# Channel attention with the pair's images at partitions 0 and 64, and its stages a step apart

### What does this kernel compute?

```python
qkv = h @ qkv_w.T + qkv_b                       # h: (64 images, 49 tokens, 256)
q, k, v = (qkv[..., 0, :], qkv[..., 1, :], qkv[..., 2, :])
scale = np.float32(1.0 / np.sqrt(L // H))       # 1 / sqrt(49)
w = jax.nn.softmax(jnp.einsum('ncq,nck->nqk', q, k * scale), axis=2)
a = jnp.einsum('nqk,nck->ncq', w, v)
```

### Which lines change?

The queries and keys of the pair's two images are written to partitions 0 to 63 and 64 to 112 of one tile, and a score is a product over the 49 rows of its image. The query weights carry -scale, so that the row's minimum is the bias of Exp. All biases, those of the values too, enter as a matmul of a row of biases. Turn is two steps behind the projection and attending three; values and results share a PSUM tile with two buffers, and the values have a 50th column that holds WS, so that the attending product also yields the row sums. VectorE copies values and scaled results to SBUF, and GpSimd splits both. The steps are written out one after another, without a loop. GpSimd also clears the semaphores of the stage before. The diff, cut to its core (the removed lines, which stand above, are left out):

```diff
...
+V_SLOTS = 3
...
+BOTH = SLOT + TOK
...
+            handle = ctx.enter_context(nc.semaphore(name))
+            keep["used_up"].append(handle)
+            return handle
...
+        bias_raw = sb("qkv_b_raw", [33, 3 * D])
+        bias_hi = sb("qkv_b_hi", [33, 3 * D], F16)
+        bias_rows = sb("qkv_bias_rows", [P, 3 * D], F16)
...
+        qk_pair = sb("qk_pair", [P, 2, 2, 2 * D], F16)
+        lowest = sb("lowest", [P, 2, DC])
...
+        et_pair = sb("exps_t_pair", [P, 2, 2, 2, DC, D], F16)
+        v_raw = sb("v_raw", [P, 2, DC, 2, TOK])
+        v_pair = sb("v_pair", [P, V_SLOTS, 2, DC, 2, TOK + 1], F16)
+        inv = sb("inv_sums", [P, 2, DC * 2])
+        a_raw = sb("attended_raw", [P, 2, DC * 2, TOK])
...
+        ps_qk = psum("ps_qk", [P, 2, 512])
+        ps_va = psum("ps_v_and_attended", [P, 2, 512])
...
+
+        cleared, loaded = sem("queue_cleared"), sem("qkv_loaded")
+        w_hi, bias_zeroed, bias_hi_made, w_lo, prep_g = sem("qkv_w_hi"), sem("qkv_bias_zeroed"), sem("qkv_bias_hi"), sem("qkv_w_lo"), sem("qkv_prep_g")
+        projected, qk_hi, qk_split = sem("projected_qk"), sem("qk_hi"), sem("qk_split")
+        scored, lowest_found, exps_made = sem("scored"), sem("lowest_found"), sem("exps_made")
...
+        va_made, inv_made, va_taken = sem("v_and_attended_made"), sem("inv_made"), sem("v_and_attended_taken")
+        v_hi, v_split = sem("v_hi"), sem("v_split")
+        a_hi, a_split = sem("a_hi"), sem("a_split")
...
+        def attended_in(j):
+            return ps_va[:, j % 2, D:D + DC * 2 * (TOK + 1)].rearrange("p (b t) -> p b t", t=TOK + 1)
+
+        def pair_at(j, lag):
+            p = j - lag
+            return p if 0 <= p < PAIRS else None
+
+        STEPS = range(PAIRS + 4)
...
+            sp.dma_start(bias_raw[0:1, :], d["qkv0_b"]).then_inc(loaded, 16)
+            sp.dma_start(bias_raw[32:33, :], d["qkv0_b"]).then_inc(loaded, 16)
+            sp.wait_ge(prep_g, 5)
...
+            pool.memset(v_pair[:, :, :, :, :, TOK:TOK + 1].rearrange("p s a m i t -> p (s a m i) t"), 0.0).then_inc(prep_g, 1)
+            pool.memset(zeros[:, :], 0.0).then_inc(prep_g, 1)
+            pool.wait_ge(prep_g, 4)
...
+            for slot in range(V_SLOTS):
+                pool.memset(v_pair[:, slot, HI, :, :, TOK:TOK + 1].rearrange("p m i t -> p (m i) t"), WS).then_inc(prep_g, 1)
+
+            for handle in keep["used_up"]:
+                pool.sem_clear(handle)
+
+            for j in STEPS:
+                p = pair_at(j, 1)
+                if p is not None:
+                    slot = p % V_SLOTS
+                    pool.wait_ge(va_taken, p + 1)
+                    if p >= V_SLOTS:
+                        pool.wait_ge(va_made, p - V_SLOTS + 4)
+                    pool.tensor_copy(v_pair[:, slot, HI, :, :, 0:TOK].rearrange("p m i t -> p (m i) t"),
+                                     v_raw[:, p % 2, :, :, :].rearrange("p m i t -> p (m i) t")).then_inc(v_hi, 1)
+                    pool.wait_ge(v_hi, p + 1)
+                    pool.tensor_tensor(v_pair[:, slot, LO, :, :, 0:TOK].rearrange("p m i t -> p (m i) t"),
+                                       v_raw[:, p % 2, :, :, :].rearrange("p m i t -> p (m i) t"),
+                                       v_pair[:, slot, HI, :, :, 0:TOK].rearrange("p m i t -> p (m i) t"), ALU.subtract).then_inc(v_split, 1)
+                p = pair_at(j, 4)
+                if p is not None:
+                    pool.wait_ge(va_taken, j)
+                    cols = slice(p * PT, (p + 1) * PT)
+                    a = a_raw[:, (j - 1) % 2, :, :].rearrange("p (m i) t -> p m (i t)", i=2)
+                    pool.tensor_copy(attended_t[:, HI, :, cols], a).then_inc(a_hi, 1)
+                    pool.wait_ge(a_hi, p + 1)
+                    pool.tensor_tensor(attended_t[:, LO, :, cols], a, attended_t[:, HI, :, cols], ALU.subtract).then_inc(a_split, 1)
...
+            act.wait_ge(loaded, 48)
+            for part, factor in ((slice(0, D), -scale * WS), (slice(D, 3 * D), WS)):
+                act.activation(w_pair[:, HI, :, part], w_raw[:, :, part], ACT.Copy, scale=factor).then_inc(w_hi, 1)
+            act.wait_ge(bias_zeroed, 1)
+            for part, factor in ((slice(0, D), -scale * WS), (slice(D, 3 * D), WS)):
+                act.activation(bias_rows[0:1, part], bias_raw[0:1, part], ACT.Copy, scale=factor).then_inc(bias_hi_made, 1)
+                act.activation(bias_hi[32:33, part], bias_raw[32:33, part], ACT.Copy, scale=factor).then_inc(bias_hi_made, 1)
+
+            def qk_hi_(p):
+                act.wait_ge(projected, p + 1)
+                if p >= 2:
...
+                act.activation(qk_pair[0:BOTH, p % 2, HI, :], ps_qk[0:BOTH, p % 2, :], ACT.Copy, scale=1.0 / WS).then_inc(qk_hi, 1)
+
+            def exp(p, i):
+                act.wait_ge(lowest_found, 2 * p + i + 1)
+                if p >= 1:
+                    act.wait_ge(turned, 2 * p - 1 + i)
+                for m in range(DC):
+                    act.activation(exps[:, i, m, :], ps_s[:, i, m, :], ACT.Exp, bias=lowest[:, i, m:m + 1], scale=-1.0).then_inc(exps_made, 1)
+
+            def et_hi_(p, i):
+                act.wait_ge(turned, 2 * p + i + 1)
+                if p >= 2:
+                    act.wait_ge(va_made, p + 2)
+                act.activation(et_pair[:, p % 2, i, HI, :, :], ps_e[:, i, :, :], ACT.Copy).then_inc(et_hi, 1)
+
+            for j in STEPS:
+                p = pair_at(j, 2)
+                if p is not None:
+                    exp(p, 0)
+                    exp(p, 1)
+                if pair_at(j, 0) is not None:
+                    qk_hi_(j)
+                if p is not None:
+                    et_hi_(p, 0)
+                    et_hi_(p, 1)
...
+            dve.memset(bias_rows[:, :], 0.0).then_inc(bias_zeroed, 1)
+            for n, (part, factor) in enumerate(((slice(0, D), -scale * WS), (slice(D, 3 * D), WS))):
+                dve.wait_ge(w_hi, n + 1)
+                dve.scalar_tensor_tensor(w_pair[:, LO, :, part], w_raw[:, :, part], factor, w_pair[:, HI, :, part],
+                                         ALU.mult, ALU.subtract).then_inc(w_lo, 1)
+            for n, (part, factor) in enumerate(((slice(0, D), -scale * WS), (slice(D, 3 * D), WS))):
+                dve.wait_ge(bias_hi_made, 2 * n + 2)
+                dve.scalar_tensor_tensor(bias_rows[32:33, part], bias_raw[32:33, part], factor, bias_hi[32:33, part],
+                                         ALU.mult, ALU.subtract).then_inc(w_lo, 1)
+
+            def qk_lo(p):
...
+                dve.scalar_tensor_tensor(qk_pair[0:BOTH, p % 2, LO, :], ps_qk[0:BOTH, p % 2, :], 1.0 / WS, qk_pair[0:BOTH, p % 2, HI, :],
...
+
+            def find_lowest(p, i):
+                dve.wait_ge(scored, 2 * p + i + 1)
+                dve.tensor_reduce(lowest[:, i, :], ps_s[:, i, :, :], AX.X, ALU.min).then_inc(lowest_found, 1)
+
+            def et_lo(p, i):
+                dve.wait_ge(et_hi, 2 * p + i + 1)
+                dve.tensor_tensor(et_pair[:, p % 2, i, LO, :, :], ps_e[:, i, :, :], et_pair[:, p % 2, i, HI, :, :],
...
+            def take(j):
+                dve.wait_ge(va_made, j + 1)
+                p = pair_at(j, 3)
+                out = None
+                if p is not None:
+                    dve.reciprocal(inv[:, j % 2, :, None], attended_in(j)[:, :, TOK:TOK + 1]).then_inc(inv_made, 1)
+                if pair_at(j, 0) is not None:
+                    if j >= 2:
+                        dve.wait_ge(v_split, j - 1)
+                    out = dve.tensor_copy(v_raw[:, j % 2, :, :, :].rearrange("p m i t -> p (m i t)"), ps_va[:, j % 2, 0:DC * PT])
+                if p is not None:
+                    if p >= 2:
+                        dve.wait_ge(a_split, p - 1)
+                    dve.wait_ge(inv_made, p + 1)
+                    out = dve.tensor_tensor(a_raw[:, j % 2, :, :], attended_in(j)[:, :, 0:TOK],
+                                            inv[:, j % 2, :, None].to_broadcast([P, DC * 2, TOK]), ALU.mult)
+                out.then_inc(va_taken, 1)
+
+            for j in STEPS:
+                p = pair_at(j, 2)
+                if 1 <= j <= PAIRS + 3:
+                    take(j - 1)
+                if pair_at(j, 0) is not None:
+                    qk_lo(j)
+                if p is not None:
+                    et_lo(p, 0)
+                if pair_at(j, 1) is not None:
+                    find_lowest(j - 1, 0)
+                    find_lowest(j - 1, 1)
+                if p is not None:
+                    et_lo(p, 1)
...
+            def queries_and_keys(p):
+                if p >= 2:
+                    pe.wait_ge(qk_split, p - 1)
+                for i, rows in enumerate((SLOT, TOK)):
+                    pe.matmul(ps_qk[i * SLOT:i * SLOT + rows, p % 2, :], ones[:, 0:rows], bias_rows[:, 0:2 * D], start=True, stop=False,
+                              skip_group_check=True)
...
+                    for a, b in ((HI, HI), (HI, LO), (LO, HI)):
```

(214 more changed lines are left out.)

11 lines of the change are left out of this document (removed).

### What did one profiled run look like?

One profiled execution on the slowest core, in us unless ns is written; L12 is line 12 of the kernel. 1 busy time (PEld: TensorE's weight loads), 2 busy tenths in 40 slices (PEclk: granted clock), 3 DMA queues, 4 the chain that ended last, 5 costly groups with the idle time before them and its releaser, 6 DMA issues. The chain is left out here.

```text
span 2143.6 us, 71723 instructions
## 1 busy us (share of the span) xinstructions
PE 1779.1 (83%) x29315; PEld 1135.4 (53%) x29316; DVE 1334.7 (62%) x2918; ACT 1148.8 (54%) x2338; POOL 1005.0 (47%) x707
## 2 busy tenths in 40 slices
PE   5657777630889999329999999999999999999966
PEld 4435555420778889215555555555555555555544
DVE  7958877760454454575666666666665666656668
ACT  3337767320444444235666666666666666666444
POOL 4510000146000000456777777777777777777521
PEclk9869999855899999659999999999999999999979
DMA  3351000102332221321000000000000000000001
GB/s 118 86 234 68 0 0 0 46 27 93 119 118 87 79 78 50 98 63 33 27 3 27 28 3 27 3 27 28 3 28 3 28 26 5 27 3 3 3 16 46
DMA packets 41111, 94.30 MB, mean 44 GB/s; under 512 B 5980, under 2 KB 23648, under 8 KB 38818
## 3 DMA queue, kind: packets, MB, share of 16 engines
q1 hardware_dynamic: 35700, 77.45, 10.5%
q0 software_dynamic: 4736, 12.85, 1.9%
q10 hardware_dynamic: 432, 0.39, 0.1%
HBM read 58.76 MB, written 31.92 MB: 42 GB/s over the span
## 5 line engine op out<-in xcount | busy, mean ns | idle before, releaser
L1670 PE MATMUL ps_kv<-layer_w_pair,pair 128*128 128x512 f16 x2304 | 545.8, 380 | 0.0
L1600 DVE SCALAR_TENSOR_TENSOR kv<-ps_kv,kv_b 128x512 f32<-128x512 f32 x384 | 265.4, 691 | 380.5 <-PE ps_kv L1670 363.5
L1497 POOL TENSOR_TENSOR kv_pair<-kv,kv_pair 128x1024 f16<-128x1024 f32 x192 | 409.7, 2134 | 136.6 <-ACT kv_pair L1538 136.6
L1670 PEld LDWEIGHTS ps_kv<-layer_w_pair,pair 128*128 128x128 f16 x2304 | 209.4, 98 | 226.7 <-issue 0.6
L1538 ACT ACTIVATE kv_pair<-kv 128x1024 f16<-128x1024 f32 x192 | 200.9, 1047 | 128.6 <-DVE kv L1600 128.6
L1508 POOL TENSOR_TENSOR outer_pair<-outer,outer_pair 128x1024 f16<-128x1024 f32 x96 | 204.8, 2134 | 129.2 <-ACT outer_pair L1568 129.2
L1568 ACT ACTIVATE outer_pair<-outer 128x1024 f16<-128x1024 f32 x96 | 101.5, 1057 | 230.4 <-DVE outer L1619 230.4
L130 PE MATMUL ps_q_or_x<-pair,layer_w_pair 128*128 128x392 f16 x1152 | 213.5, 334 | 7.2 <-PEq L1195 7.2
L130 PE MATMUL ps_q_or_x<-y_pair,layer_w_pair 128*128 128x392 f16 x1152 | 209.7, 332 | 1.2 <-DVE state L1627 1.2
L130 PEld LDWEIGHTS ps_q_or_x<-pair,layer_w_pair 128*128 128x128 f16 x1152 | 111.1, 96 | 102.5 <-DVE layer_w_pair L1374 7.6
L130 PEld LDWEIGHTS ps_q_or_x<-y_pair,layer_w_pair 128*128 128x128 f16 x1152 | 113.4, 99 | 90.8 <-issue 6.5
(11 more groups left out here) (255 smaller groups left out, 3244.7 us busy)
## 6 DMA issues: line engine op xcount, KB each, us to landing
queue<-zeros SPq DMA_DIRECT2D x21, 512.0 KB, 5.9
patches<-in_patches_dram SPq DMA_DIRECT2D x25, 384.0 KB, 3.1
layer_w_raw<-in_qkv_w_dram SPq DMA_DIRECT2D x12, 768.0 KB, 4.2
expert_w_raw<-in_in_w_dram SPq DMA_DIRECT2D x8, 1024.0 KB, 4.9
expert_w_raw<-in_out_w_dram SPq DMA_DIRECT2D x8, 1024.0 KB, 7.4
x_tile<-queue SPq DMA_DIRECT2D x28, 256.0 KB, 2.8
answers<-y_tile SPq DMA_DIRECT2D x27, 256.0 KB, 2.2
answers<-zeros SPq DMA_DIRECT2D x8, 512.0 KB, 6.7
```

The costliest lines, as they stand in the source:

```text
L1497: pool.tensor_tensor(kv_pair[:, parity, j, LO], kv[:, j], kv_pair[:, parity, j, HI], ALU.subtract).then_inc(kv_split, 1)
L1600: dve.scalar_tensor_tensor(kv[:, j, p % BATCH, :], ps_kv[:, p % 2, :], 1.0 / WS, kv_b[:, s, :], ALU.mult, ALU.add).then_inc(kv_copied, 1)
L1670: mm = pe.matmul(ps_kv[:, p % 2, :], x, w_qkv[:, b, m, D:3 * D], start=(n == 0), stop=(n == len(terms) - 1))
```

### What were the times without the change?

| what | value |
|---|---|
| time, median of 3 runs | 2145.61 us (2144.24 to 2147.84) |
| profiled execution, its own time | 2145.3 us |
| its span in the trace | 2143.6 us |
| busy in 214 to 268 us (54.00 us), PE / DVE / ACT / POOL | 42.28 / 43.42 / 38.39 / 0.00 us |
| granted TensorE clock in that stretch | 0.96 |

### What was predicted before the run?

Bound before: the circle of projection, query and key split, scores, exps, turn. Breaking it takes a step from 7.38 to 5.1 us: 31 steps give 71 us, less 5, so 2145.6 - 66 = 2080 us, range 2061 to 2114.

### Did it help?

The edit saved 3.9% of the run time.

| what | before | after |
|---|---|---|
| median time | 2144.9 us (2143.0 to 2147.8) | 2061.4 us (2057.4 to 2066.1) |
| ratio, 95% interval | | 0.961 (0.9587 to 0.9634) |
| profiled execution / span in its trace | 2145.3 / 2143.6 us | 2057.4 / 2055.7 us |
| last write of the stage (memset of chan_b's padding) | 387.8 us | 298.8 us |

The profiled execution of after is the quickest of its four, so the spans differ by 87.9 us where the medians differ by 83.6. Channel attention accounts for all of it: it ends 89.0 us earlier, and what follows takes about as long as before.

A forecast was written before the change was run, and what follows sets the result against it.

The forecast's parts named there:

- That no engine was full before and that TensorE waited for the exps: Channel attention step before the change: no engine full, TensorE idle 1.44 us until the exps arrive.
- That half-array matmuls of the two images overlap: Projection and scores on TensorE: half-array matmuls overlap as later 64x64 ones do, 9.4 ns each where columns need about 20.
- halves one after the other: Rival: half-array matmuls run in sequence, TensorE needs 6.7 us, a step 7.6 us with waits, 2157 us; slower 0.06.
- TensorE's work in a step, forecast at 4.6 us: Queries and keys 1.6, turn 0.85, scores 0.7, values 0.65, attending 0.8: 4.6 us a step.
- VectorE, forecast at 4.3 us: VectorE per step: four 128x512 passes at about 0.64 us, a fifth pass, about 1 us for values and results.
- With waits I take 5.1 us: Step after the change: TensorE's 4.6 us plus waits gives 5.1 us, where it was 7.38.
- Two more steps of drain and preparation: Ends of the channel attention stage: two more drain steps and a little preparation cost 5 us of the 71 us gain.
- the mean step of before, 7.38 us: Pair-to-pair step before the change, from first bias matmul at 143.3 us to last at 372.1 us: 31 steps.
- That small work moves to GpSimd: Small work on values and results in each step goes to GpSimd, which was idle; no separate size given.

### Why was the prediction right, and where it fell short?

The main cause: a step of channel attention went from 7.10 us (7.38 in the mean) to 4.73 us because TensorE, which stood idle 1.64 us of each step, no longer waits at all, and its work fell from 5.46 to 4.73 us although it issues more matmuls. The forecast of 2080 us (2061 to 2114) had this mechanism. The measured 2061.4 us lies at the edge of its range, and two of the four executions lie below it (2057.4 and 2060.4 us), so that it fell inside was partly luck.

- That no engine was full before and that TensorE waited for the exps: right. With exps and turn (the transposes of the exponentials) put back to one step behind the projection, and the order of ScalarE's and VectorE's passes with them, TensorE waits 1.55 us before each turn, and the kernel takes 2112.2 us, 51 us more.
- That half-array matmuls of the two images overlap, read from 64x64 matmuls of a later stage at 9.4 ns each: right, and the change hangs on it. With full-array work put between the two images' matmuls a step takes 7.21 us and the kernel 2139.7 us; with the stages in the same order and the images together it takes 2059.8 us. With the pairs so broken, the rest of the change brings 0.3%. For halves one after the other the forecast had 6.7 us of work, waits on top to 7.6 us, and 2157 us; the 7.21 us are all work, without a wait. Of these 80 us some 69 are the lost overlap, by an estimate from the starts of neighbouring matmuls; the rest comes with more changes between half and whole array. The two prices, 51 and 80 us, are not shares of the gain: each is a condition for it. The Trainium skill, page "TensorE: Matmul & The Clock Gate", section "Part 3: Packing small matmuls — row/col tiling", says that matmuls in different column tiles run concurrently and gives 2.38 times for three of them. This case agrees: two halves took 1.63 us together and 1.63 and 1.62 us apart.
- TensorE's work in a step, forecast at 4.6 us: measured 4.73. The turn was the term furthest off (0.85 forecast, 1.02 measured), the scores took 0.77 for 0.7. VectorE, forecast at 4.3 us (the terms given for it add up to 4.2), is busy 3.75 us of a step (23.76 of 30 us).
- "With waits I take 5.1 us": this step of the prediction failed. There are no waits on TensorE once the pipeline is full. The exps of the last pair end about 0.5 us before its turn begins (246.16 and 246.66 us), so the circle of scores, minimum, exps and turn closes inside TensorE's own work. Leaving out 12 of the values' and attending's matmuls shortened the step to 4.35 us and the kernel by 11.6 us, so even with 0.38 us less work TensorE stayed full. The mean step came out at 4.64 us, as the first steps lack some stages, and 31 x (5.1 - 4.64) = 14 us of the miss of 19.
- Two more steps of drain and preparation were to give 5 us back: this failed too, and is the rest of the miss. From its first matmul to its last write the stage took 248.1 us and takes 159.9, 88.2 less, and the 31 steps explain 84.9 of that, so its two ends together became 3.3 us shorter.
- The sum took the mean step of before, 7.38 us, and rightly so. It holds four steps of about 8.4 us in which the granted clock was at 0.50, 1.2 GHz. In the changed kernel it stays at 1.00 from 145 to 285 us, so these steps' extra time, 4 x 1.3 us, came back too. That the gaps brought the clock down is not shown: with exps and turn put back, TensorE stops 1.55 us in every step and is busy 15.36 of 20 us, the same share as before (5.46 of 7.10), and the clock still reads 1.00 from 180 to 280 us.
- That small work moves to GpSimd: true, but hardly a cause of the gain. With its four passes a step on ScalarE and VectorE the kernel takes 2063.0 us, 1.6 more. In the changed kernel VectorE waits 1.04 us and ScalarE 0.61 us in just that place.
- What the single pass over queries and keys, the second PSUM buffers and the written-out steps give by themselves was not measured.

### What carries over to other kernels?

When a pipeline waits on a circle of several engines, add up the bottleneck engine's own work first and ask whether one more step between the stages lets it run without a break; if the rest of the circle then closes in less than that sum, the step is the sum, with nothing added for waits. Matmuls that use half of the array's rows or columns cost as much as full ones when they run alone (0.216 us from start to start for 512 columns in one half, 0.218 in the kernel before, where they fill 98 of 128 columns of the array) and come in pairs for the price of one when the other half is free, so put full-array work around such pairs and never between them. Work moved off an engine that already waits in that place brought next to nothing here (1.6 us).

### What was unexpected of the hardware?

Putting one image's half-array matmuls behind the other's in the program did not run them one after the other. The kernel with this order alone took 2087.6 us, 26 more. In its trace the second image's first matmul started at 245.01 us, 0.67 us behind the first image's first and ahead of three of its matmuls that stand before it in the program; queries and keys took 2.30 us, between the 1.63 of the interleaved order and the 3.25 of separated halves. Section "Part 3: Packing small matmuls — row/col tiling" of the Trainium skill's page "TensorE: Matmul & The Clock Gate" says that matmuls keep the program's order in start and end; the starts in this trace do not, and the measurement decides. And a group of half-array matmuls takes longer than its columns: seven of 512 columns take 1.63 us, where 7 x 512 columns at 2.4 GHz make 1.49 us. It makes no difference whether they run alone, as both halves together also take 1.63 us. Within the group they start 0.216 us apart, and most of the surplus lies at its end, where the next full-array matmul starts 0.31 us behind the last one: some 0.1 us for that change.
